# Length-1 chunks of a windowed LSTM placed between the recurrent steps of lengths 2 to 4

### Which function is being tuned?

```python
for p in range(1, MAX_SKIP + 1):
    nw = Tv // p
    wins = h[:, :nw * p, :].reshape(Bv * nw, p, Hd)
    last = _lstm_last(Wih[p - 1], Whh[p - 1], bih[p - 1], bhh[p - 1], wins)
    idx = jnp.arange(nw) * p + (p - 1)
    h = h.at[:, idx, :].set(last.reshape(Bv, nw, Hd))
...
def step(carry, x_t):
    h, c = carry
    g = x_t @ Wih.T + h @ Whh.T + bias
    i, f, gg, o = jnp.split(g, 4, axis=-1)
    c = jax.nn.sigmoid(f) * c + jax.nn.sigmoid(i) * jnp.tanh(gg)
    h = jax.nn.sigmoid(o) * jnp.tanh(c)
```

### Which lines change?

The list of steps is written out in another order. Chunks of length 1 stand one by one between steps of lengths 2 to 4, and each chunk of a longer length comes after the shorter ones that it reads. Since a recurrent step no longer always follows its own previous time step, TensorE waits for that step by its place in the list; and a length-1 step, which may now stand between two time steps of a recurrent chunk, makes its cell in the buffer of the input gate instead of the shared cell buffer, so that the recurrent chunk's cell stays. The number and form of all instructions stay as they are.

```diff
+    order = ((1, 0, 0), (1, 1, 0), (2, 0, 0), (1, 2, 0), (2, 0, 1), (1, 3, 0), (2, 1, 0), (2, 1, 1),
+             (3, 0, 0), (3, 0, 1), (1, 4, 0), (3, 0, 2), (1, 5, 0), (2, 2, 0), (2, 2, 1),
+             (3, 1, 0), (3, 1, 1), (1, 6, 0), (3, 1, 2), (4, 0, 0), (4, 0, 1), (1, 7, 0), (4, 0, 2), (4, 0, 3),
+             (2, 3, 0), (2, 3, 1), (3, 2, 0), (3, 2, 1), (3, 2, 2), (4, 1, 0), (4, 1, 1), (4, 1, 2), (4, 1, 3))
+    return [chunk[p, c] + (t,) for p, c, t in order]
...
+def before(n):
+
+    p, w0, nw, t = STEPS[n]
+    return STEPS.index((p, w0, nw, t - 1))
...
+            def cell_of(n):
+
+                return "gi" if STEPS[n][0] == 1 else "cell"
...
-                        pe.wait_ge(h_hi[L].sem, h_hi[L].done(0, splits(n)))
+                        pe.wait_ge(h_hi[L].sem, h_hi[L].done(0, splits(before(n) + 1)))
...
-                        pe.wait_ge(h_lo[L].sem, h_lo[L].done(0, splits(n)))
+                        pe.wait_ge(h_lo[L].sem, h_lo[L].done(0, splits(before(n) + 1)))
...
-                        nc.scalar.activation(buf["tc"][:, L, 0:N], buf["cell"][:, L, 0:N],
+                        nc.scalar.activation(buf["tc"][:, L, 0:N], buf[cell_of(n)][:, L, 0:N],
...
-                            nc.vector.tensor_tensor(v["cell"], v["gi"], v["gg"], ALU.mult).then_inc(cell_made[L].sem, 1)
+                            nc.vector.tensor_tensor(v[cell_of(n)], v["gi"], v["gg"], ALU.mult).then_inc(cell_made[L].sem, 1)
```

More of the change, by code:

```diff
@@ L43, in lane_steps @@
 def lane_steps():
-    steps = []
+    chunk = {}
     for p, chunks in ((1, 8), (2, 4), (3, 3), (4, 2)):
@@ L49, in lane_steps @@
             nw = -(-(windows - w0) // (chunks - c))
-            steps += [(p, w0, nw, t) for t in range(p)]
+            chunk[p, c] = (p, w0, nw)
             w0 += nw
-    return steps
+    order = ((1, 0, 0), (1, 1, 0), (2, 0, 0), (1, 2, 0), (2, 0, 1), (1, 3, 0), (2, 1, 0), (2, 1, 1),
[3 rows of a table added]
+    return [chunk[p, c] + (t,) for p, c, t in order]
 STEPS = lane_steps()
+def before(n):
+    p, w0, nw, t = STEPS[n]
+    return STEPS.index((p, w0, nw, t - 1))
 def last_writer(n):
```

### What did one profiled run look like?

The page is one execution under the profiler, slowest core; times in us unless marked ns, Lnnn a source line. Parts: engine busy times, 40 slices in busy tenths (PEclk is TensorE's granted clock), DMA queues, the critical chain, the costliest instruction groups (busy, mean ns, idle before and its releaser), DMA issues.

```text
span 856.2 us, 17520 instructions
## 1 busy us (share of the span) xinstructions
PE 778.5 (91%) x6039; PEld 629.1 (73%) x6039; DVE 667.2 (78%) x1547; ACT 606.2 (71%) x1235; POOL 331.9 (39%) x387
## 2 busy tenths in 40 slices
PE   4999979899999898997479999999999999987993
PEld 4999967677788686776457788787888777775662
DVE  6899867987777867575667888888889888883564
ACT  2677749966665564654457888888888898874765
POOL 5378700000000412000812455555555555554766
PEclk9999999999999999998869999999999999996997
DMA  8000000000000000001000000000000000000112
GB/s 331 3 2 1 1 1 1 0 1 1 0 1 1 0 1 1 0 1 57 0 1 2 2 2 1 0 0 0 0 0 0 0 0 0 1 2 1 38 62 99
DMA packets 5959, 13.15 MB, mean 15 GB/s; under 512 B 913, under 2 KB 2194, under 8 KB 5650
## 3 DMA queue, kind: packets, MB, share of 16 engines
q1 hardware_dynamic: 5906, 12.47, 4.0%
HBM read 8.28 MB, written 4.19 MB: 15 GB/s over the span
## 4 chain that ended last, share of the span: by engine, by line
PE 40%; POOL 4%; ACT 4%; DVE 3%; issue 2%; POOLq 0%; ACTq 0%; DVEq 0%
PE ps L1662 7%; PE ps L1673 7%; PE ps L1686 4%; PE ps L1597 3%; PE ps L1656 3%; PE ps L1610 3%; PE ps L1819 2%; PE ps L1635 2%; PE ps L1604 2%; PE ps L1628 2%; PE ps L1637 2%; PE ps L1640 2%; PE ps L1809 2%; ACT y L1326 1%; POOL rs L1157 1%
## 5 line engine op out<-in xcount | busy, mean ns | idle before, releaser
L798 PE MATMUL ps<-Hhi,WX 128*128 128x512 f32 (+2 forms) x460 | 154.3, 401 | 10.0 <-ACT go_l L842 5.7
L798 PEld LDWEIGHTS ps<-Hhi,WX 128*128 128x128 f32 x460 | 88.3, 192 | 35.0 <-ACT go_l L842 12.1
L842 ACT ACTIVATE l_room<-ps,bias 128x512 f32<-128x512 f32 (+2 forms) x98 | 65.9, 673 | 64.1 <-PE ps L798 62.0
L1239 ACT ACTIVATE prob<-ps,negmax 128x256 f32<-128x256 f32 x256 | 100.6, 485 | 4.6 <-DVE negmax L1390 3.7
L915 POOL TENSOR_TENSOR room<-Hhi,Hlo 128x512 f32<-128x512 f32 x12 | 18.8, 1590 | 203.4 <-DVE Hlo L903 203.4
L798 PE MATMUL ps<-Hlo,WX 128*128 128x512 f32 (+2 forms) x230 | 91.3, 397 | 0.0
L1390 DVE TENSOR_REDUCE negmax<-ps 128x4 f32<-128x1024 f32 x64 | 78.3, 1223 | 12.0 <-PE ps L1662 11.4
L1398 DVE TENSOR_TENSOR probT<-ps,probT 128x512 f16<-128x512 f32 x128 | 82.2, 683 | 5.8 <-ACT probT L1248 5.4
L798 PE MATMUL ps<-hhi_l,WH 128*128 128x512 f32 (+2 forms) x256 | 75.3, 396 | 7.2 <-DVE hhi_l L901 7.2
L1248 ACT ACTIVATE probT<-ps 128x512 f16<-128x512 f32 x128 | 69.3, 595 | 10.7 <-PE ps L1673 10.7
L1673 PE MATMUL ps<-ident,prob 128*128 128x128 f32 x512 | 69.2, 279 | 6.2 <-ACT prob L1239 4.2
(11 more groups left out here) (207 smaller groups left out, 2097.1 us busy)
## 6 DMA issues: line engine op xcount, KB each, us to landing
X<-in_x SPq DMA_DIRECT2D x8, 512.0 KB, 8.1
out<-res SPq DMA_DIRECT2D x16, 256.0 KB, 2.0
room<-in_Wih SPq DMA_DIRECT2D x1, 1024.0 KB, 12.0
room<-in_Whh SPq DMA_DIRECT2D x1, 1024.0 KB, 13.0
l_room<-in_rows SPq DMA_DIRECT2D x1, 576.0 KB, 3.3
adjT<-in_adjT SPq DMA_DIRECT2D x1, 256.0 KB, 2.7
adj_sb<-in_adj SPq DMA_DIRECT2D x1, 256.0 KB, 4.0
l_room<-in_W SPq DMA_DIRECT2D x2, 128.0 KB, 2.8
```

What stands on the lines that cost most here:

```text
L798: return nc.tensor.matmul(ps[:, 4 * L + g, 0:N], W[:, w, p - 1, g * P:(g + 1) * P], v, start=start, stop=stop)
L842: a = nc.scalar.activation(buf[dst[g]][:, L, 0:N], ps[:, 4 * L + g, 0:N], ACT.Tanh if g == G else ACT.Sigmoid, bias=bias[:, 4 * (p - 1) + ...
L1239: last = nc.scalar.activation(prob[:, s % 2, h, :], scores(s)[:, h, :], ACT.Exp, bias=negmax[:, s % 2, h:h + 1])
```

### How fast was the old version?

| | |
|---|---|
| median of 3 runs | 861.6 us (858.3 to 862.03) |
| profiled execution | 857.96 us, span 856.2 us |
| matmuls of the LSTM stage (line 798) | first start 126.6 us, last about 396 us |
| TensorE busy over the span | 778.5 us (91%) |
| VectorE busy | 667.2 us (78%) |
| ScalarE busy | 606.2 us (71%) |
| GpSimd busy | 331.9 us (39%) |

### What was expected?

TensorE was taken to bound the recurrent stage, busy 19.70 of 20 us once recurrent steps begin. The terms 11 + 12 - 4 - 2 = 17 us, taken as 15 on 861.6, gave 877 us, range 866 to 886.

### Did it help?

Change in run time: +2.6%.

The changed kernel takes 883.18 us, median of four runs (882.66 to 884.79), against 861.3 us for four runs of the kernel before: ratio 1.0264, 95% interval 1.0236 to 1.0292. It is slower by about 22 us. The profiled execution took 883.5 us, with a span of 881.7 us. Before, the profiled execution was the quickest of its kernel (857.96 us), and in the two traces the stage also begins at different times (126.6 and 128.9 us), before anything that the change touches. So the stage itself is compared: from the start of its first matmul to that of its last it takes 395.5 - 126.6 = 268.9 us before and 421.8 - 128.9 = 292.9 us after, 24.0 us more.

What follows compares the result with a forecast made beforehand.

Steps and rivals of the forecast that it cites:

- Which chunks wait: Recurrent stage: (2,0), (2,1), (2,2) directly follow length-1 chunks they read; (3,0), (3,1), (3,2), (4,0), (4,1) directly follow recurrent steps.
- How long they wait: At those chunks' starts, TensorE waits for the low part: three of 3.7 us make 11, five of about 2.4 make 12.
- That spreading the length-1 steps saves 6 us of small waits: Recurrent stage: six length-1 steps among recurrent ones save 6 x 0.7, about 4 us; 1 to 2 us of small waits filled.
- The way to the other side: Mixed order: ScalarE and VectorE less behind, results before TensorE asks, only filling left, 856 us; faster by over 0.5%: 0.10.
- overlap with idle time that was there already: Recurrent stage: some new waits overlap existing idle time, so 15 us is taken instead of 17.

### Why was the prediction right, and where it was not?

The forecast was 877 us, in a range of 866 to 886, slower with a chance of 0.82. Measured were 883.18 us against 861.3. Direction and place were right; one term was left out and two were mis-sized, and these errors partly cancel. Steps are named (length, chunk, time step t), chunks (length, chunk); small waits are TensorE's waits in the stage other than the eight long ones and the one with which the stage begins.

The main cause is that the new order puts eight chunks directly behind the step whose result they read, with TensorE stopped in front of each until VectorE has stored the low part: 26.4 us in eight waits, shown by the trace. With the length-1 chunks still spread, but a step between every such pair, the kernel took 859.09 us, against 859.75 for the kernel before and 883.18 for the changed one. All of the loss hangs on those neighbours.

**Which chunks wait: right.** The forecast named (2,0), (2,1), (2,2) behind length-1 chunks and (3,0), (3,1), (3,2), (4,0), (4,1) behind recurrent steps. The eight long waits in the trace are these eight.

**How long they wait: mis-sized, most for the three.** Behind a recurrent step 2.4 us each was forecast, and 2.53 to 2.97 came. Behind a length-1 chunk the forecast took 3.7 us out of 4.2 read from the trace before, on the ground that part of it was ScalarE's backlog. It came to 4.24, 4.40 and 4.30. Two things were wrong with the 3.7. The 4.2 was counted from a matmul's start at 172.73, before which TensorE had already waited 0.39 us for ScalarE; from the end of the matmul before it, at 172.34, to the low part at 176.91 it is 4.6 us. And most of the backlog stayed: ScalarE read the second lane's output gate 1.4 us after the matmul that made it had ended there, and still 1.0, 1.1 and 1.0 us after it ahead of the three waits. In sum the three were forecast as 11 us and measured 12.9, the five as 12 and 13.5, all eight as 23 and 26.4.

**That spreading the length-1 steps saves 6 us of small waits: right in its mechanism, too small in all.** The step said that a length-1 step among recurrent ones no longer waits for ScalarE, 0.7 us for each of six, and that 1 to 2 us more would be filled elsewhere. Three of the six, (1,4), (1,6) and (1,7), stand alone between steps with t > 0: they took 4.3, 4.3 and 4.4 us, against 4.97 in the row before, and TensorE's waits for ScalarE in the stage fell from 5.7 to 0.2 us. The other three stand next to a long wait or to the chunk that had one, where a saving can't be told from it. The neighbours matter: with the chunks spread so that each stood beside another step with t = 0, and no direct follower, the waits for ScalarE were 5.6 us. The small waits fell by 11.0 us in all (13.5 to 2.5), more than forecast, because the waits for the parts of the hidden state fell too, from 7.8 to 2.3 us. Two of those, 2.6 and 2.3 us, had stood beside GpSimd's additions. With nothing spread and only the five followers of recurrent steps they were gone as well; that the long waits of TensorE, which let ScalarE and VectorE catch up, removed them is likely, but wasn't isolated.

**The clock: left out.** The sum counted the waits at the pace of the full clock. Each long wait was followed by a stretch at the lower level, 1.2 GHz, in which matmuls of 512 columns started 0.43 instead of 0.24 us apart. With useless matmuls in front of the waits, which left the waits as long but TensorE busy, the kernel took 873.98 us instead of 883.18. So some 8 to 10 us are what the waits cost after they were over. Of the stage's 24.0 us, the waits' balance is 26.4 - 11.0 = 15.4, and 8.6 are left, which fits.

**The way to the other side: fell.** ScalarE and VectorE were to be early enough for the results to be there in time, with 856 us. No follower found its result ready. Even with the followers moved away, 859.09 us was reached and not 856.

Term by term, the forecast was 23 - 6 = 17 us, less 2 for overlap with idle time that was there already, that is 15. The traced stage shows 26.4 - 11.0 + 8.6 = 24.0 us, and the medians 21.9. The missing clock term and the longer waits pull one way, by 8.6 and 3.4 us; the small waits pull the other way, as they fell by 3.0 us more than the 8 that were taken off for them and for the overlap. That 877 us came within 6 us of the measured time owes something to this.

### What carries over to other kernels?

When steps of a long in-order list are reordered, write beside each consumer the last producer it waits for, and count the distance. The price of distance zero is the whole chain from the end of the producer's last matmul to the stored result, less the work that stands between, and it can be read in the trace before the change, where the chain runs with nobody waiting at its end. A start that itself stands behind a wait is the wrong place to count from; here that took 0.39 us off each of three waits. Add what the clock does after such a gap: 26.4 us of idle time on TensorE cost some 8 to 10 us more once they were over. And a step that is cheap for the limiting engine but dear for the next one is a filler only where it stands alone: a length-1 step took 4.3 to 4.4 us between two steps with t > 0, and 4.97 in a row of its kind.

### What was not expected of the hardware?

Inside the stage the clock fell behind the waits of 2.61 and 2.28 us in the kernel before and behind all eight of 2.53 to 4.40 us in the changed one. It is not a sure thing at the lower end: in the kernel that kept only the three followers of length-1 chunks, a wait of 2.33 us, with one of 0.51 us close behind it, was followed by full clock (1.00 from 339.4 to 350 us). Behind the single waits of up to 1.05 us it stayed full. In the kernel with the filled waits a pair of 1.51 and 0.50 us was followed by half clock at one place (granted 0.57 from 382 to 386 us) and by full clock at the other (1.00 from 289 to 293 us). What decides between such gaps these runs don't tell.
